# Graph attention on one core: the next tile's transposes come ahead of the output product, and the softmax runs two tiles ahead

## The chip, the cores and the metric

The kernel runs on one core of one Trainium2 chip. The metric is the device time of one execution in microseconds (us); lower is better. A tile here is 128 tokens, one per partition.

## The reference, cut to what matters

The program computes two layers of a graph transformer on 2048 tokens of width 512. The change touches only the output half of the first layer's multi-head attention. All tokens belong to graph 0, and `num_graphs` is 32, so attention is computed in 32 groups of 64 tokens, with 8 heads of 64.

```python
attn = jnp.einsum('bnhd,bmhd->bnmh', q, k) * scale
attn = attn.at[b_idx, loc_src, loc_dst].add(eb)
attn = jax.nn.softmax(attn, axis=2)
out = jnp.einsum('bnmh,bmhd->bnhd', attn, v).reshape(n_total, hid)
return out @ Wo + bo
...
x = x + _L0_gnn_ref(xn, batch0, edge_index, edge_attr_16, ...) + _L0_mix_ref(...)
```

The scores with their edge terms already lie in `G.BIAS` when this stage begins; the result of the linear attention (`_L0_mix_ref`) is read back from memory as `mix`.

## The kernel before, in words

The stage is the function `graph_attention`, between two barriers of all engines. It goes over 16 tiles of 128 tokens (two graphs of 64 tokens each). Each engine has its own written-out queue, and semaphores order the engines against each other. For tile t:

- DVE, `scores(t)`: the row maximum per head (`top`, L1196) and scores minus maximum into `s` (L1200). `s` has two buffers.
- ACT, `exponentials(t)`: two exponentials (L1251), one for each graph of the tile, into `prob`, which has two buffers; `prob` of the other graph's columns stays zero.
- PE, `turned(t)`: 8 transposes of `prob` into `psP` (L1282), two PSUM buffers of four heads.
- ACT, `transposed(t)`: two copies of `psP` into `probT` (L1258), one buffer.
- PE, `values(t)`: 8 products of `probT` with the values `v` into `psO` (L1293), with a column of ones that gives the sum of a row. The trace counts 16 instructions for them.
- DVE, `weighed(t)`: reciprocal of the sums (L1206) and two multiplications into `o` (L1212).
- PE, `heads(t)`: 4 transposes of `o` into `psT` (L1302).
- ACT, `output(t)`: copy of `psT` to `oTh`, the rounded part (L1264). DVE, `rest_o(t)`: the rest `oTl` (L1218).
- PE, `outputs(t)`: 12 products of 512 columns with Wo, itself split into `woh` and `wol` (L1313, L1316), into `psY`.
- DVE, `residual(t)`: adds `psY` to `X` (L1223), and `stats(t)`: the layer norm's statistics of the new tile (L244).

POOL adds `mix` to `X` (L1190) as the loads land. SP loads `mix` and `v` and writes `G.adj` to memory; once in two tiles it waits for `o_done`, the end of a tile's `values`.

The order of the queues before: PE runs `turned(t)`, `values(t)`, `outputs(t-1)`, `heads(t)`. DVE runs `scores(t+1)`, `weighed(t)`, `residual(t-1)`, `rest_o(t)`, `stats(t-1)`. ACT runs `transposed(t)`, `exponentials(t+1)`, `output(t)`. An engine takes its queue in order, so a wait holds up all that stands behind it. The waits that the argument needs are these:


- `scores(t)` waits for `p_ready`, `exponentials(t-2)` done; `exponentials(t)` waits for `s_ready`, `scores(t)` done.
- `turned(t)` waits for both exponentials of t, and for the copies of t-1 that free `psP`.
- `transposed(t)` waits for `t_done` (`turned(t)`) and for `o_done` of `values(t-1)`, which frees `probT`; `values(t)` waits for `pT_ready` of `transposed(t)` and for `o_ready` of `weighed(t-1)`.
- `weighed(t)` waits for `o_done` of `values(t)`; `heads(t)` for `weighed(t)`; `output(t)` for `heads(t)`; `rest_o(t)` for `output(t)`; `outputs(t)` for `output(t)`, `rest_o(t)` and `residual(t-1)`; `residual(t)` for `outputs(t)`.

Of the kernel before, what the change touches and what calls it, by code (L numbers as in the profile page):

```python
# [21 lines left out]
ACT = mybir.ActivationFunctionType  # L22
# [6 lines left out]
NT = N_TOK // P  # L29
# [1106 lines left out]
def graph_attention(nc, G, W):  # L1136


    with Phase(nc, "attn") as ph:
        v = W.v  # L1140
        v.append(ph.sb("v1", [P, 2, HEADS, VW]))
        woh, wol = (ph.sb(n, [P, DC, D], F32R) for n in ("woh", "wol"))
# [16 lines left out]
        S = type("Sems", (), dict(zip(names, ph.sems(*names))))  # L1159
# [5 lines left out]
        @block.sync  # L1165
        def _(sp):
            def load(t):
                n = slice(t * D, (t + 1) * D)
                if t >= RING:
                    sp.wait_ge(S.x_biased, t - RING + 1 + BASE)  # L1170
                sp.dma_start(mix[:, t % RING], G.mix_dram[:, n]).then_inc(mix_in[t % RING], 16)
            for t in range(RING - 1):
                load(t)
            for t in range(NT):
                if t + RING - 1 < NT:
                    load(t + RING - 1)
                if t % 2 == 0 and t < NT - 2:
                    if t:
                        sp.wait_ge(S.o_done, t + BASE)
                    W.load_values(sp, G, t // 2 + 1, v_in[(t // 2 + 1) % 2])  # L1180
                sp.dma_start(G.adj_dram[:, t * PIECE:(t + 1) * PIECE], G.adj[:, t * PIECE:(t + 1) * PIECE]
                             ).then_inc(S.adj_out, 16)
            sp.wait_ge(S.adj_out, 16 * NT + BASE)
# [8 lines left out]
        @block.vector  # L1192
        def _(dve):
            def scores(t, j):
                heads = G.BIAS[:, t * D:(t + 1) * D].rearrange("p (m h) -> p h m", h=HEADS)
                dve.tensor_reduce(top[:, j], heads, AX.X, ALU.max).then_inc(S.top_ready, 1)  # L1196
                if t >= 2:
                    dve.wait_ge(S.p_ready, 2 * (t - 1) + BASE)
                dve.wait_ge(S.top_ready, t + 1 + BASE)
                dve.tensor_tensor(s[:, j], heads, top[:, j].unsqueeze(2).to_broadcast([P, HEADS, GRAPH]),  # L1200
                                  ALU.subtract).then_inc(S.s_ready, 1)

            def weighed(t):
                sums = psO[:, :, 0:4 * VW].rearrange("p r (h d) -> p r h d", h=4)
                dve.wait_ge(S.o_done, t + 1 + BASE)
                dve.reciprocal(rsum[:, :].rearrange("p (r h) -> p r h", r=2),  # L1206
                               sums[:, :, :, DH]).then_inc(S.rsum_ready, 1)
                dve.wait_ge(S.rsum_ready, t + 1 + BASE)
                if t:
                    dve.wait_ge(S.oT_done, t + BASE)  # L1210
                for r in range(2):
                    dve.tensor_tensor(o[:, 4 * r:4 * r + 4], sums[:, r, :, 0:DH],  # L1212
                                      rsum[:, 4 * r:4 * r + 4].unsqueeze(2).to_broadcast([P, 4, DH]),
                                      ALU.mult).then_inc(S.o_ready, 1)

            def rest_o(t):
                dve.wait_ge(S.oT_hi, t + 1 + BASE)
                dve.tensor_tensor(oTl[:, :, :], psT[:, :, :], oTh[:, :, :], ALU.subtract).then_inc(S.oT_lo, 1)  # L1218

            def residual(t):  # L1220
                dve.wait_ge(S.y_done, t + 1 + BASE)
                dve.wait_ge(S.x_biased, t + 1 + BASE)
                dve.tensor_tensor(G.X[:, t], G.X[:, t], psY[:, :], ALU.add).then_inc(S.x_ready, 1)  # L1223

            def stats(t):
                dve.wait_ge(S.x_ready, t + 1 + BASE)
                tile_stats(dve, G, t).then_inc(S.stats, 1)
            scores(0, 0)
            dve.wait_ge(S.w_hi, 1 + BASE)
            dve.tensor_tensor(wol[:, :, :], W.wo[:, :, :], woh[:, :, :], ALU.subtract).then_inc(S.w_lo, 1)  # L1230
            for t in range(NT):
                if t + 1 < NT:
                    scores(t + 1, (t + 1) % 2)
                weighed(t)
                if t:
                    residual(t - 1)
                rest_o(t)
                if t:
                    stats(t - 1)
            residual(NT - 1)  # L1240
            stats(NT - 1)

        @block.scalar
        def _(act):
            def exponentials(t, j):
                act.wait_ge(S.s_ready, t + 1 + BASE)
                if t >= 2:
                    act.wait_ge(S.t_done, (t - 1) * 2 + BASE)
                for g in range(2):
                    h = slice(g * GRAPH, (g + 1) * GRAPH)  # L1250
                    act.activation(prob[h, j, :, h], s[h, j], ACT.Exp).then_inc(S.p_ready, 1)  # L1251

            def transposed(t):
                for r in range(2):
                    act.wait_ge(S.t_done, t * 2 + r + 1 + BASE)
                    if r == 0 and t:
                        act.wait_ge(S.o_done, t + BASE)
                    act.activation(probT[:, r], psP[r][:, :, :], ACT.Copy).then_inc(S.pT_ready, 1)  # L1258

            def output(t):  # L1260
                act.wait_ge(S.oT_done, t + 1 + BASE)
                if t:
                    act.wait_ge(S.y_done, t + BASE)
                act.activation(oTh[:, :, :], psT[:, :, :], ACT.Copy).then_inc(S.oT_hi, 1)  # L1264
            act.activation(woh[:, :, :], W.wo[:, :, :], ACT.Copy).then_inc(S.w_hi, 1)
            act.wait_ge(S.prob_zero, 1 + BASE)
            exponentials(0, 0)
            for t in range(NT):
                transposed(t)
                if t + 1 < NT:  # L1270
                    exponentials(t + 1, (t + 1) % 2)
                output(t)

        @block.tensor
        def _(pe):
            def turned(t):
                pe.wait_ge(S.p_ready, (t + 1) * 2 + BASE)
                for r in range(2):
                    if t:
                        pe.wait_ge(S.pT_ready, (t - 1) * 2 + r + 1 + BASE)  # L1280
                    for h in range(4):
                        mm = pe.transpose(psP[r][:, h], prob[:, t % 2, 4 * r + h], G.ident[:, :])  # L1282
                    mm.then_inc(S.t_done, 1)

            def values(t):
                if t:
                    pe.wait_ge(S.o_ready, t * 2 + BASE)
                if t % 2 == 0 and t:
                    pe.wait_ge(v_in[t // 2 % 2], 16 * ((t // 2 + 1) // 2) + BASE)
                for r in range(2):  # L1290
                    pe.wait_ge(S.pT_ready, t * 2 + r + 1 + BASE)
                    for h in range(4):
                        mm = pe.matmul(psO[:, r, h * VW:(h + 1) * VW], probT[:, r, h],  # L1293
                                       v[t // 2 % 2][:, t % 2, 4 * r + h], start=True, stop=True)
                mm.then_inc(S.o_done, 1)

            def heads(t):
                pe.wait_ge(S.o_ready, t * 2 + 2 + BASE)
                if t:
                    pe.wait_ge(S.oT_lo, t + BASE)  # L1300
                for c in range(DC):
                    mm = pe.transpose(psT[:, c], o[:, 2 * c:2 * c + 2].rearrange("p h d -> p (h d)"), G.ident[:, :])  # L1302
                mm.then_inc(S.oT_done, 1)

            def outputs(t):
                pe.wait_ge(S.oT_hi, t + 1 + BASE)
                if t == 0:
                    pe.wait_ge(S.w_lo, 1 + BASE)
                else:
                    pe.wait_ge(S.x_ready, t + BASE)  # L1310
                for c in range(DC):
                    for i, a in enumerate((woh, wol)):
                        pe.matmul(psY[:, :], oTh[:, c], a[:, c], start=(c + i == 0), stop=False)  # L1313
                pe.wait_ge(S.oT_lo, t + 1 + BASE)
                for c in range(DC):
                    mm = pe.matmul(psY[:, :], oTl[:, c], woh[:, c], start=False, stop=(c == DC - 1))  # L1316
                mm.then_inc(S.y_done, 1)
            for t in range(NT):
                turned(t)
                values(t)  # L1320
                if t:
                    outputs(t - 1)
                heads(t)
            outputs(NT - 1)


# [2148 lines left out]
```

## Time and profile before

| what | us |
|---|---|
| median of three executions | 2680.94 (2680.63 to 2685.64) |
| the profiled execution | 2686.56 |
| its span from the first to the last instruction | 2684.8 |
| the stage of the change, first to last instruction | 780.8 to 899.9 |
| PE busy in the whole span | 2286.9 (85%) |
| DVE busy | 1624.4 (61%) |
| ACT busy | 1142.0 (43%) |

Views used: the timeline (instructions in order of time), the busy time and granted clock of short windows, and the release that the timeline puts behind each wait. PE is the matmul part of TensorE, PEld its weight loads. A matmul's end is modelled, so the starts of successive PE rows are the safer reading. A granted clock of 1.00 is 2.4 GHz and 0.50 is 1.2 GHz.

### The profile page before, as it was taken

To read this page: it belongs to the slowest core of one execution; us is meant where nothing else is said; L and a number is where in the kernel's file an instruction comes from. 1 tells how busy PE (TensorE), PEld (TensorE's weight loads), DVE (VectorE), ACT (ScalarE), POOL (GpSimd) and SP (SyncE) were. 2 spreads that over 40 slices of the span, in tenths; PEclk is the share of its full clock that TensorE was granted. 3 is DMA by queue.
4 is the path that set the end of the run, shared out by engine and by line. 5 is a ranking of instruction groups with operands and counts; after the bars stand their busy time and mean duration, and the time that the engine had idled before them with its cause. 6 is when DMAs were issued, how large, how long until landed. Compare 5 with 4: busy or idle time off the path is not lost. (4 is left out here: it accounts for less than half of the span.)

```text
span 2684.8 us, 42304 instructions
## 1 busy us (share of the span) xinstructions
PE 2286.9 (85%) x14187; PEld 1872.3 (70%) x14187; DVE 1624.4 (61%) x2728; ACT 1142.0 (43%) x2516; POOL 1011.0 (38%) x1124
## 2 busy tenths in 40 slices
PE   5699896989879639999999959898998896897885
PEld 4698785555558438999999747787896575586771
DVE  6544483999978346666666465665212485545765
ACT  3211213999964226666666412111323221424650
POOL 0677776777762022322233141000000064305655
PEclk9799897999989869999999979899899898898995
DMA  7211554122124122314144142211200111213646
GB/s 245 82 52 36 178 188 171 49 67 71 46 91 161 69 94 94 130 57 175 50 153 153 40 159 68 59 49 31 76 25 4 61 32 30 81 32 118 193 135 196
DMA packets 110426, 255.25 MB, mean 95 GB/s; under 512 B 36856, under 2 KB 41720, under 8 KB 107712
## 3 DMA queue, kind: packets, MB, share of 16 engines
q1 hardware_dynamic: 72768, 160.60, 17.5%
q0 software_dynamic: 37232, 90.62, 10.9%
q8 instruction: 80, 1.31, 0.2%
q10 hardware_dynamic: 272, 2.10, 0.2%
q14 instruction: 74, 0.61, 0.1%
HBM read 248.06 MB, written 83.82 MB: 124 GB/s over the span
## 5 line engine op out<-in xcount | busy, mean ns | idle before, releaser
L2922 POOL DMA_INDIRECT rec_dram<-rec,rec_place x256 | 272.1, 1063 | 88.5 <-issue 82.5
L1966 PE MATMUL expertsA__psH<-expertsA__xh,expertsA__w1h 128*128 128x256 f32 x736 | 208.4, 283 | 9.5 <-DVE expertsA__w1l L1906 7.1
L1966 PE MATMUL expertsA__psH<-expertsA__xh,expertsA__w1l 128*128 128x256 f32 x736 | 207.4, 282 | 0.0
L1966 PE MATMUL expertsA__psH<-expertsA__xl,expertsA__w1h 128*128 128x256 f32 x736 | 207.3, 282 | 0.0
L839 DVE TENSOR_SCALAR graph_cols<-graph_number,graph_rec 128x512 f16<-128x512 f16 x384 | 194.3, 545 | 0.0
L894 PE MATMUL graph_psA<-graph_cols,graph_row 128*128 128x512 f16 x384 | 116.2, 384 | 57.3 <-DVE graph_cols L839 57.3
L1978 PE MATMUL expertsA__psY<-expertsA__w2h,expertsA__hh 128*128 128x512 f32 x368 | 148.1, 403 | 5.9 <-issue 5.9
L1966 PEld LDWEIGHTS expertsA__psH<-expertsA__xh,expertsA__w1h 128*128 128x128 f32 x736 | 140.2, 191 | 11.1 <-issue 7.3
L1978 PE MATMUL expertsA__psY<-expertsA__w2h,expertsA__hl 128*128 128x512 f32 x368 | 146.0, 397 | 0.0
L1978 PE MATMUL expertsA__psY<-expertsA__w2l,expertsA__hh 128*128 128x512 f32 x368 | 146.0, 397 | 0.0
L1864 ACT ACTIVATE expertsA__w2h<-expertsA__w 128x1024 fp32r<-128x1024 f32 x92 | 89.8, 1048 | 125.0 <-PE expertsA__psY L1978 125.0
L1809 POOL DMA_INDIRECT expertsA__b<-in_A_b,A_owner x23 | 22.1, 961 | 317.0 <-DVE expertsA__y L1925 316.4
L1966 PEld LDWEIGHTS expertsA__psH<-expertsA__xl,expertsA__w1h 128*128 128x128 f32 x736 | 139.9, 190 | 1.0
L1966 PEld LDWEIGHTS expertsA__psH<-expertsA__xh,expertsA__w1l 128*128 128x128 f32 x736 | 140.3, 191 | 0.0
L900 PEld LDWEIGHTS graph_psB<-graph_bias,graph_row 128*128 128x128 f32 x768 | 114.6, 193 | 34.1 <-ACT graph_sums L803 9.7
L1932 DVE TENSOR_TENSOR expertsA__hl<-expertsA__raw,expertsA__hh 128x256 fp32r<-128x256 f32 x184 | 74.1, 422 | 104.8 <-ACT expertsA__hh L1883 102.6
L850 DVE TENSOR_TENSOR graph_adj<-graph_adj,graph_psA 128x512 f32 x192 | 129.5, 674 | 4.8 <-PE graph_psB L900 3.7
L791 ACT ACTIVATE graph_far<-iota,graph_rec 128x128 f32<-128x128 f32 x384 | 130.6, 390 | 0.0
L759 POOL TENSOR_TENSOR graph_bias<-graph_hot,graph_rec 128x256 f32<-128x256 f16 x192 | 125.0, 651 | 9.9 <-DVE graph_hot L835 9.9
L773 POOL TENSOR_TENSOR BIAS<-BIAS,graph_sums 128x128 f32 x192 | 93.4, 486 | 78.0 <-ACT graph_sums L803 74.0
L900 PE MATMUL graph_psB<-graph_bias,graph_row 128*128 128x128 f32 x768 | 120.9, 280 | 0.0
L1879 ACT ACTIVATE expertsA__raw<-expertsA__psH,expertsA__b 128x256 f32<-128x256 f32 x184 | 84.1, 469 | 66.9 <-PE expertsA__psH L1966 64.5
(650 smaller groups left out, 7099.2 us busy)
## 6 DMA issues: line engine op xcount, KB each, us to landing
ys_dram<-expertsA__y SPq DMA_DIRECT2D x23, 512.0 KB, 2.9
ys_dram<-expertsB__y SPq DMA_DIRECT2D x23, 512.0 KB, 2.9
adj_dram<-graph_adj SPq DMA_DIRECT2D x16, 512.0 KB, 5.4
nmean_adj<-adj_dram SPq DMA_DIRECT2D x16, 512.0 KB, 3.6
av_dram<-aproj_av SPq DMA_DIRECT2D x8, 528.0 KB, 3.1
attn_v<-av_dram SPq DMA_DIRECT2D x8, 528.0 KB, 4.2
sort_owner<-key_dram SPq DMA_DIRECT2D x2, 2048.0 KB, 17.6
X<-in_x SPq DMA_DIRECT2D x1, 4096.0 KB, 33.3
```

The lines of the kernel that those rows point to most:

```text
L759: pool.tensor_tensor(bias[:, n], hot[:, u, c:c + 2].unsqueeze(3).to_broadcast([P, 2, 16, HEADS]), rec[:, u, c:c + 2, 0:HEADS].unsqueeze(2) ...
L773: pool.tensor_tensor(a, a, sums[:, g % 2], ALU.add).then_inc(S.bias_added, 1)
L791: act.activation(far[:, g % 2, i], G.iota512[:, 0:P], ACT.Abs, scale=-1.0, bias=rec[:, u, c + i, 8:9]).then_inc(S.far_ready, 1)
L839: dve.tensor_scalar(cols[:, n, i], number16[:, :], rec[:, u, c + i, 9:10], None, ALU.is_equal).then_inc(S.cols_ready, 1)
L850: dve.tensor_tensor(a, a, psA[g % RING][:, :].rearrange("p (t c) -> p t c", t=NT), ALU.add).then_inc(S.adj_added, 1)
L894: pe.matmul(psA[n][:, :], row16[:, n, i], cols[:, n, i], start=(i == 0), stop=(i == 1))
L900: mm = pe.matmul(psB[g % 2][:, 0:BCOLS], row[:, n, i], bias[:, n, i].rearrange("p r h -> p (r h)"), start=(i == 0), stop=(i == 1))
L1864: act.activation(w2h[:, n], w2[:, n], ACT.Copy).then_inc(S.w2_hi, 1)
L1879: act.activation(raw[:, f % RAW], psH[(u * FC + f) % RING][:, 0:BLK], ACT.Gelu, bias=b1[:, u, f:f + 1]).then_inc(S.gelu_done, 1)
L1966: mm = pe.matmul(psH[(u * FC + f) % RING][:, 0:BLK], a[:, c, n], b[:, c], start=(c + k == 0), stop=(c == DC - 1 and k == 2))
L1978: mm = pe.matmul(psY[j][:, :], a[:, u, f, j * P:(j + 1) * P], b[:, n], start=(f + k == 0), stop=(f == FC - 1 and k == 2))
L2922: pool.indirect_dma_start(out=G.rec_dram, out_offset=bass.IndirectOffsetOnAxis(ap=G.rec_place[:, j:j + 1], axis=0), in_=G.rec[:, j], in_of ...
```

## The change

On PE, `turned(t+1)` is issued right behind `values(t)` and ahead of `outputs(t-1)`; `turned(0)` stands ahead of the loop. On DVE, `scores(1)` is computed ahead of the loop, and in the loop `scores(t+2)` comes behind `weighed(t)` where `scores(t+1)` came ahead of it. On ACT, the split of Wo (`woh`) moves behind `exponentials(0)`, `exponentials(1)` and `transposed(0)` stand ahead of the loop, and a turn of the loop is `exponentials(t+2)`, `transposed(t+1)`, `output(t)`. No instruction is added or removed, and no wait is changed. The queues of SP and POOL are as they were.

```diff
@@ DVE
             scores(0, 0)
+            scores(1, 1)
             dve.wait_ge(S.w_hi, 1 + BASE)
             dve.tensor_tensor(wol[:, :, :], W.wo[:, :, :], woh[:, :, :], ALU.subtract).then_inc(S.w_lo, 1)
             for t in range(NT):
-                if t + 1 < NT:
-                    scores(t + 1, (t + 1) % 2)
                 weighed(t)
+                if t + 2 < NT:
+                    scores(t + 2, t % 2)
                 if t:
                     residual(t - 1)
                 rest_o(t)
@@ ACT
-            act.activation(woh[:, :, :], W.wo[:, :, :], ACT.Copy).then_inc(S.w_hi, 1)
             act.wait_ge(S.prob_zero, 1 + BASE)
             exponentials(0, 0)
+            act.activation(woh[:, :, :], W.wo[:, :, :], ACT.Copy).then_inc(S.w_hi, 1)
+            exponentials(1, 1)
+            transposed(0)
             for t in range(NT):
-                transposed(t)
+                if t + 2 < NT:
+                    exponentials(t + 2, t % 2)
                 if t + 1 < NT:
-                    exponentials(t + 1, (t + 1) % 2)
+                    transposed(t + 1)
                 output(t)
@@ PE
+            turned(0)
             for t in range(NT):
-                turned(t)
                 values(t)
+                if t + 1 < NT:
+                    turned(t + 1)
                 if t:
                     outputs(t - 1)
                 heads(t)
```

The opening of the stage on ACT before, with what follows of the loop (`prob` is written by the exponentials, `probT` by the copies of the transposes, `oTh` by the copy of `heads`):

```order
L1265 ACTIVATE attn_woh<-attn_wo 128x2048
L1251 ACTIVATE attn_prob<-attn_s 64x8x64 x2
L1258 ACTIVATE attn_probT<-attn_psP 128x512 x2
L1251 ACTIVATE attn_prob<-attn_s 64x8x64 x2
L1264 ACTIVATE attn_oTh<-attn_psT 128x512
L1258 ACTIVATE attn_probT<-attn_psP 128x512 x2
L1251 ACTIVATE attn_prob<-attn_s 64x8x64 x2
```

The same place on ACT in the changed kernel:

```order
L1252 ACTIVATE attn_prob<-attn_s 64x8x64 x2
L1268 ACTIVATE attn_woh<-attn_wo 128x2048
L1252 ACTIVATE attn_prob<-attn_s 64x8x64 x2
L1259 ACTIVATE attn_probT<-attn_psP 128x512 x2
L1252 ACTIVATE attn_prob<-attn_s 64x8x64 x2
L1259 ACTIVATE attn_probT<-attn_psP 128x512 x2
L1265 ACTIVATE attn_oTh<-attn_psT 128x512
L1252 ACTIVATE attn_prob<-attn_s 64x8x64 x2
```

In the changed queue every pair of exponentials for the tile after next stands ahead of the copies `probT` of the next tile; before, the copies of a tile stood ahead of the exponentials of the next. The split `woh` now stands between the first two pairs of exponentials.

DVE in a turn of the loop before, from one tile's `scores` to the next tile's:

```order
L1196 TENSOR_REDUCE attn_top<-BIAS 128x8
L1200 TENSOR_TENSOR attn_s<-BIAS,attn_top 128x512
L1206 RECIPROCAL attn_rsum<-attn_psO 128x8
L1212 TENSOR_TENSOR attn_o<-attn_psO,attn_rsum 128x256 x2
L1223 TENSOR_TENSOR X<-X,attn_psY 128x512
L1218 TENSOR_TENSOR attn_oTl<-attn_psT,attn_oTh 128x512
L244 BN_STATS bn<-X 128x6
L1196 TENSOR_REDUCE attn_top<-BIAS 128x8
L1200 TENSOR_TENSOR attn_s<-BIAS,attn_top 128x512
```

DVE in the changed kernel, from one tile's `weighed` to the next tile's:

```order
L1206 RECIPROCAL attn_rsum<-attn_psO 128x8
L1212 TENSOR_TENSOR attn_o<-attn_psO,attn_rsum 128x256 x2
L1196 TENSOR_REDUCE attn_top<-BIAS 128x8
L1200 TENSOR_TENSOR attn_s<-BIAS,attn_top 128x512
L1223 TENSOR_TENSOR X<-X,attn_psY 128x512
L1218 TENSOR_TENSOR attn_oTl<-attn_psT,attn_oTh 128x512
L244 BN_STATS bn<-X 128x6
L1206 RECIPROCAL attn_rsum<-attn_psO 128x8
```

The maximum and the subtraction of a tile now stand behind the multiplications of `weighed`, where before they stood ahead of the reciprocal.

## Rows read from the trace of the kernel before

**Rows 1.** Timeline of PE, one turn: start us, us, engine, line, operation, count [idle before <-releaser].

```profile
838.74 0.48 PE L1313 MATMUL attn_psY<-attn_woh,attn_oTh 128*128 128x512 f32 x1
...
841.63 0.60 PE L1302 MATMUL attn_psT<-ident,attn_o 128*128 128x128 f32 x4
...
842.07 1.04 PE L1282 MATMUL attn_psP<-ident,attn_prob 128*128 128x128 f32 x8
...
843.50 1.97 PE L1293 MATMUL attn_psO<-attn_v,attn_probT 128*128 128x66 f32 x16 [0.39 <-ACT attn_probT L1258]
...
845.27 0.48 PE L1313 MATMUL attn_psY<-attn_woh,attn_oTh 128*128 128x512 f32 x1
```

**Rows 2.** Timeline of DVE in the same turn.

```profile
837.57 1.06 DVE L1196 TENSOR_REDUCE attn_top<-BIAS 128x8 f32<-128x512 f32 x1
...
838.73 1.20 DVE L1200 TENSOR_TENSOR attn_s<-BIAS,attn_top 128x512 f32<-128x512 f32 x1
...
839.86 0.20 DVE L1206 RECIPROCAL attn_rsum<-attn_psO 128x8 f32<-128x8 f32 x1
...
840.09 0.76 DVE L1212 TENSOR_TENSOR attn_o<-attn_psO,attn_rsum 128x256 f32<-128x256 f32 x2
...
842.89 0.69 DVE L1218 TENSOR_TENSOR attn_oTl<-attn_psT,attn_oTh 128x512 fp32r<-128x512 f32 x1 [0.38 <-ACT attn_oTh L1264]
...
843.50 0.68 DVE L244 BATCH_NORM_STATS2 bn<-X 128x6 f32<-128x512 f32 x1
...
844.10 1.06 DVE L1196 TENSOR_REDUCE attn_top<-BIAS 128x8 f32<-128x512 f32 x1
```

**Rows 3.** Timeline of ACT in the same turn.

```profile
839.97 1.28 ACT L1251 ACTIVATE attn_prob<-attn_s 64x512 f32<-64x512 f32 x2 [2.67 <-DVE attn_s L1200]
...
842.26 0.60 ACT L1264 ACTIVATE attn_oTh<-attn_psT 128x512 fp32r<-128x512 f32 x1 [1.01 <-PE attn_psT L1302]
...
842.76 1.08 ACT L1258 ACTIVATE attn_probT<-attn_psP 128x512 f32<-128x512 f32 x2
```

**Rows 4.** Timeline, the last tile's values on PE and its reciprocal on DVE.

```profile
889.41 1.97 PE L1293 MATMUL attn_psO<-attn_v,attn_probT 128*128 128x66 f32 x16 [0.39 <-ACT attn_probT L1258]
...
891.42 0.21 DVE L1206 RECIPROCAL attn_rsum<-attn_psO 128x8 f32<-128x8 f32 x1 [1.32 <-PE attn_psO L1293]
```

**Rows 5.** Timeline of the stage's start, PE, ACT and DVE.

```profile
780.82 1.91 ACT L1265 ACTIVATE attn_woh<-attn_wo 128x2048 fp32r<-128x2048 f32 x1 [5.58 <-PEq L164]
...
783.13 1.28 ACT L1251 ACTIVATE attn_prob<-attn_s 64x512 f32<-64x512 f32 x2 [0.40 <-DVE attn_s L1200]
...
786.27 3.68 PE L1293 MATMUL attn_psO<-attn_v,attn_probT 128*128 128x66 f32 x16
...
789.99 0.21 DVE L1206 RECIPROCAL attn_rsum<-attn_psO 128x8 f32<-128x8 f32 x1 [2.61 <-PE attn_psO L1293]
...
791.73 1.72 PEld L1282 LDWEIGHTS attn_psP<-ident,attn_prob 128*128 128x128 f32 x8
...
793.78 3.65 PE L1293 MATMUL attn_psO<-attn_v,attn_probT 128*128 128x66 f32 x16
...
797.19 0.77 PE L1313 MATMUL attn_psY<-attn_woh,attn_oTh 128*128 128x512 f32 x1
...
804.22 0.97 PE L1293 MATMUL attn_psO<-attn_v,attn_probT 128*128 128x66 f32 x7 [0.40 <-ACT attn_probT L1258]
```

**Rows 6.** Windows, PE only: us, PE busy (x instructions), PEclk, DMA share, GB/s.

```profile
800.00:802.00 2.00, 2.00 (x6) 0.50 0.97 380
802.00:804.00 2.00, 1.82 (x14) 0.95 1.03 413
```

**Rows 7.** Timeline, a subtraction on DVE that meets an addition on POOL.

```profile
858.14 1.29 POOL L1190 TENSOR_TENSOR X<-X,attn_mix 128x512 f32<-128x512 f32 x1 [9.34 <-DMA attn_mix<-mix_dram]
...
858.33 2.06 DVE L1200 TENSOR_TENSOR attn_s<-BIAS,attn_top 128x512 f32<-128x512 f32 x1
```

**Rows 8.** Window of a later stage, PE only, columns as in rows 6.

```profile
2500.00:2520.00 20.00, 16.47 (x109) 1.00 0.63 204
```

## The prediction

> **What bounds the kernel now.** I read the timeline first, PE's queue over one turn of the loop [rows 1]. The reader is to see five starts: the product with Wo at 838.74, the head transposes at 841.63, the transposes of `prob` at 842.07, `values` at 843.50, and the next product with Wo at 845.27, a turn of 6.53 us. Only one row in the turn has a wait: `values` stands 0.39 us idle until ACT's copy `probT`. The 4 head transposes take 0.44 from start to the next start, so the 8 of `prob` need 0.88 of the 1.43 us until `values`, and PE loses 0.55. The rest is work: 2.89 for the product, 0.44 for the head transposes, 0.88 for the transposes, 1.77 for `values`, together 5.98. PE sets the pace of this stage, with a hole of 0.55 per tile that comes from transposes and values standing next to each other.
>
> Then the same turn on DVE and ACT [rows 2, 3]. DVE runs ahead: its subtraction is done at 839.9, and the exponentials of the next tile at 841.3, before PE asks for them at 842.07. So the change aims at the right hole; the question is what the new orders of DVE and ACT do to each other.
>
> **The change on PE alone.** The transposes of t+1 go right behind `values(t)`, so their copies run under the 2.89 us product. That takes 0.55 off a turn. Everything PE waits for there is early: the exponentials of t+1 were issued a turn earlier.
>
> **The change on ACT and DVE.** The copies of t+1 now stand behind the exponentials of t+2 on ACT; these wait for `scores(t+2)`, which on DVE now stands behind `weighed(t)`, which waits for the end of `values(t)`. And `values(t+1)` waits for the copies. So there is a closed chain from `values(t)` to `values(t+1)`, and its length is a lower bound for a turn:
>
> - start of `values` to the reciprocal on DVE: 891.42 - 889.41 = 2.01 [rows 4]
> - reciprocal and multiplications: 0.23 to the first of these (839.86 to 840.09), 0.76 for the two, 0.99 [rows 2]
> - maximum to subtraction: 838.73 - 837.57 = 1.16 [rows 2]
> - subtraction to the first exponential on ACT: 839.97 - 838.73 = 1.24 [rows 2, 3]
> - two exponentials: 1.28 [rows 3]
> - first copy and the start of `values` behind it: 0.60 + (843.50 - 843.36) = 0.74 [rows 1, 3]
>
> The sum is 7.42. Before, the maximum, the subtraction and the exponentials of the next tile lay beside PE's product; now 3.68 us of them lie on the chain.
>
> There is a second one, which leaves PE out. ACT's `output(t)` stands behind the copies, DVE's `rest_o(t)` waits for it, and the next `weighed` stands behind `rest_o` and `stats`. From reciprocal to reciprocal: 0.99 + 1.16 + 1.24 + 1.28, then two copies at a spacing of 0.50 (842.26 to 842.76), 0.63 from the start of `output` to `rest_o` (842.26 to 842.89), 0.61 for this one and 0.60 for `stats` [rows 2, 3]. The sum is 7.51. `residual(t-1)` adds nothing: its product with Wo is through some 5.8 us after the start of `values(t)`, and `rest_o` comes after 8.
>
> In both sums I let each instruction end before the next starts. Successive instructions overlap by up to 0.10 here (the copies: 0.60 long, 0.50 apart), which could hold after the multiplications and after the exponentials too: the lower ends are 7.24 and 7.33. I take 7.45 for the longer, nearer its upper end, since all but two of the links carry a wait, where nothing can overlap. A turn of 7.45 against 6.55 is 0.90 more, and PE's hole grows to some 1.5 us.
>
> **The sum, from the stage's start.**
>
> - *First values.* `exponentials(0)` is as before at 783.13 [rows 5]. Behind it now come `woh` (1.91), `exponentials(1)` (1.28), and only then `transposed(0)`. `values(0)` starts at 783.13 + 1.28 + 1.91 + 1.28 + 0.74 = 788.34, where it was 786.27: **+2.1**. `scores(1)` is ready on DVE at about 783.1 + 1.16 + 1.24 = 785.5, before `exponentials(1)` at 786.3. `wol` starts when `woh` ends, at 786.3, and costs nothing: its first user is the product at about 802.
> - *Turn 0, at half clock.* Before, 786.27 to 793.78, 7.51. Now the chain, with 3.72 for `values` to the reciprocal (786.27 to 789.99) in place of 2.01: 3.72 + 5.41 = 9.13: **+1.6**.
> - *Turn 1.* Before, 793.78 to 804.22, 10.44. PE alone has 3.41 (`values`, 793.78 to 797.19), 1.75 (transposes, from 1.72 of weight loads) and 5.16 and 0.44 for the product and the head transposes (804.22 - 797.19 = 7.03, less the 0.44 and 1.43 that a turn at full clock has behind the product), if the clock again rises some 5 us after the first product: it was 0.50 until 802 and 0.95 from there [rows 5, 6]. That is 10.8, more than the chain at half clock: **+0.4**.
> - *Turns 2 to 13.* Before, the turns 2 to 14 took 889.41 - 804.22 = 85.19, 6.55 each [rows 4, 5]. Twelve turns at 7.45 give 89.4 against 78.6: **+10.8**.
> - *Turn 14.* No `exponentials(16)`, so PE's 5.98 against 6.55: **-0.6**. From `values(15)` on nothing changes.
> - *Meetings of DVE and POOL.* A subtraction that started under one of POOL's additions took 2.06 in place of 1.20 [rows 7]; it seems to wait for the addition's end (859.43) and take 0.96 from there. Before, PE's product hid that; on the chain it counts in full. Between none and three such meetings in the stage give 0 to 2.6; I take **+1.0**.
>
> SP's and POOL's queues are not moved. SP's wait on `o_done` comes two turns and more ahead of the values that it loads, and longer turns give it more room.
>
> Together +15.3. The profiled execution took 2686.56 and would take about 2702; the median of the runs shown is 5.6 lower, and on it the forecast is 2680.9 + 15.3 = **2696 us**. Its own range: both chains at their lower ends (12 turns by 0.12, 1.4), no meeting and 0.5 less at the start give 2693; the upper ends (0.7) and 1.6 more of meetings give 2699.
>
> **The rivals.**
>
> *PE's clock.* More holes for PE could keep the clock down, or let it fall. In a turn PE had work in all but 0.39 of 6.53 us [rows 1]; the same 6.14 in 7.45 are 82%. In a later stage PE is 16.47 of 20 us busy, also 82%, at a granted 1.00 [rows 8], which speaks against it. The Trainium skill, "TensorE: Matmul & The Clock Gate", section "A second HAM failure mode: psum-queue depth-cycling", says that frequent short idle times between groups of matmuls make the clock go back and forth between half and full; by that rule this change would lose more than its chain, and the later stage just named does not show it. In rows: at half clock a turn is PE's 3.41 + 1.75 + 5.2 + 0.9 = 11.3 us. If the rise comes one turn later, the cost is 3.9 more, 2700; if the clock stays down in all 12 turns it is 46 more, 2742. The rise itself is the likelier trouble: at half clock the chain fits beside PE's own work, so PE is as busy as before when it rises. I give 0.08 to a turn late or more.
>
> *The chain does not close, and PE's gain counts.* If DVE's maximum and subtraction started early, the exponentials of t+2 would be done before PE's transposes, and a turn would be PE's 5.98. That gives 13 x -0.57 = -7.4, -1.4 in turn 0, +0.4 and +2.1 at the start, so -6.3 and 2674.6, faster. It needs a chain under 6.55 to gain anything, 0.9 shorter than the rows give, and 1.5 shorter for all of it. For it speaks only that durations on the chain may overlap more than shown; against it that each link is a semaphore wait or the order of a queue, and that both excerpts of the queues show `prob` ahead of `probT` and `attn_top` behind `attn_o`. I give 0.04.
>
> *The chain closes, but is short.* If each of the eight links before `rest_o` were some 0.05 shorter than its rows, as they could be where the later instruction stands ready in its queue, turns of 7.05 give 12 x 0.50 = 6.0, with 2.1 + 1.6 + 0.4 - 0.6 for the start and turn 14: +9.5, 2690.4. I give 0.07.
>
> **How the numbers follow.** The forecast has 0.81. The range from 2689 to 2704 takes in the forecast's own, the short chain, and one turn late at half clock from the upper end (2699 + 3.9, with a little for the other terms). A measurement of this kernel can tell about 0.2% from no change, 5.4 us. Faster by more: 0.03, most of the unclosed chain. Within: 0.03, the rest of it and part of the short chain. Slower: 0.94.
>
> **What would show it.** In the changed kernel's profile the starts of `values` stand 7.3 to 7.5 apart from the third tile on, and 6.0 between the last two. The wait of PE's `values` for ACT's `probT` grows from the 0.39 us of a turn [rows 1] to some 1.3; ACT's exponentials wait for DVE's `attn_s`, and the copies follow them with no wait. DVE's `oTl` waits longest for ACT's `oTh`. The clock rises between 806 and 809. The first `values` starts at 788.3. It is wrong if `values` starts less than 6.6 apart, if the copies come ahead of the exponentials in time, or if the window of the stage shows half clock after 812.

## The result

Eight timed runs of each kernel, taken side by side on the chip: before 2687.1 us median (2680.6 to 2689.8), changed 2698.3 us (2693.9 to 2706.5). The ratio is 1.0048, 95% interval 1.0036 to 1.0061, so the change makes the kernel 10 to 16 us slower. The forecast was 2696, some 15 us more than before. It started from 2680.9, the median of three of these eight executions of the kernel before; from the median of the eight, 2687.1, the same 15.3 us would have given 2702.4. So the difference is the number to compare: 15.3 forecast, 10 to 16 measured, and part of the nearness of 2696 to 2698.3 is the choice of the start.

The changed kernel's profiled execution took 2699.06 us (span 2697.3), 12.5 more than the one of before. The stage itself, from the first maximum on DVE to the end of the last statistics, went from 780.84 to 899.89 before, 119.1 us, and goes from 778.97 to 912.37 in the changed kernel, 133.4 us. That is 14.3 us more; the rest of the program was 1.8 us shorter in this execution, and ahead of the stage, where the two kernels do the same, it was 1.9.

### The profile after

PE, DVE and ACT in one turn of the changed kernel (timeline; L1286 are the transposes, L1297 `values`, L1306 the head transposes, L1317 and L1320 the product with Wo):

```profile
850.90 1.97 PE L1297 MATMUL attn_psO<-attn_v,attn_probT 128*128 128x66 f32 x16 [1.49 <-ACT attn_probT L1259]
...
852.71 1.04 PE L1286 MATMUL attn_psP<-ident,attn_prob 128*128 128x128 f32 x8
852.97 0.19 DVE L1206 RECIPROCAL attn_rsum<-attn_psO 128x8 f32<-128x8 f32 x1
853.20 0.76 DVE L1212 TENSOR_TENSOR attn_o<-attn_psO,attn_rsum 128x256 f32<-128x256 f32 x2
...
853.87 1.18 DVE L1196 TENSOR_REDUCE attn_top<-BIAS 128x8 f32<-128x512 f32 x1
...
855.15 1.20 DVE L1200 TENSOR_TENSOR attn_s<-BIAS,attn_top 128x512 f32<-128x512 f32 x1
...
856.38 1.28 ACT L1252 ACTIVATE attn_prob<-attn_s 64x512 f32<-64x512 f32 x2 [4.65 <-DVE attn_s L1200]
856.39 0.60 PE L1306 MATMUL attn_psT<-ident,attn_o 128*128 128x128 f32 x4
...
857.68 1.09 ACT L1259 ACTIVATE attn_probT<-attn_psP 128x512 f32<-128x512 f32 x2
...
858.43 1.97 PE L1297 MATMUL attn_psO<-attn_v,attn_probT 128*128 128x66 f32 x16 [1.44 <-ACT attn_probT L1259]
858.66 0.60 ACT L1265 ACTIVATE attn_oTh<-attn_psT 128x512 fp32r<-128x512 f32 x1
859.29 0.69 DVE L1218 TENSOR_TENSOR attn_oTl<-attn_psT,attn_oTh 128x512 fp32r<-128x512 f32 x1 [2.02 <-ACT attn_oTh L1265]
859.90 0.68 DVE L244 BATCH_NORM_STATS2 bn<-X 128x6 f32<-128x512 f32 x1
...
860.50 0.19 DVE L1206 RECIPROCAL attn_rsum<-attn_psO 128x8 f32<-128x8 f32 x1
```

A turn is 858.43 - 850.90 = 7.53 us, where it was 6.53 [rows 1]. PE now waits 1.44 us for the copy `probT` in each turn, where it waited 0.39. Reading the chain forward from the reciprocal at 852.97: multiplications 853.20, maximum 853.87, subtraction 855.15, exponentials 856.38, copies 857.68, `output` 858.66, `rest_o` 859.29, statistics 859.90, and the next reciprocal at 860.50. From one reciprocal to the next it is 7.53 us, with no time between links but the waking over a semaphore. This reciprocal carries no wait: by the distance read in [rows 4], `psO` was ready at about 858.43 + 2.01 = 860.44, 0.06 earlier. Both chains of the prediction are thus as good as equally long, and the one without PE is the longer.

The waits from 790 to 915, from turn 0 on without the stage's first waits (who waited for whom: us in total, times, longest):

```profile
ACT attn_prob L1252 <- DVE attn_s L1200: 68.7, 14, 6.7
...
DVE attn_oTl L1218 <- ACT attn_oTh L1265: 24.0, 16, 2.9
...
PE attn_psO L1297 <- ACT attn_probT L1259: 16.3, 11, 3.0
```

ACT stands 4.65 us in a turn at the exponentials of t+2, until 856.38, while the 8 transposes of t+1 began at 852.71 and need about 1 us; that is the place where the order of a queue, and no data, holds the copies up. The run e1 below tests it.

PE's clock is the second thing to see (windows: us, PE busy, granted clock, DMA share, GB/s):

```profile
812.00:814.00 2.00, 1.18 (x11) 1.00 0.00 0
814.00:816.00 2.00, 2.00 (x12) 0.51 0.00 0
816.00:818.00 2.00, 2.00 (x9) 0.64 0.77 108
818.00:820.00 2.00, 2.00 (x10) 1.00 1.01 397
...
838.00:840.00 2.00, 2.00 (x9) 0.50 0.00 0
...
876.00:878.00 2.00, 2.00 (x9) 0.50 0.72 180
```

Before, the clock stayed at 1.00 from 804 to the stage's end. In the changed kernel it went down to 0.50 three times, for some 3 us each, at 814, 838 and 876. The turn of the first dip took 7.95 us; those of the other two 7.52 and 7.52.

### The profile page after: what moved, and what is told of

It is laid out like the page before. It is cut to its first block and busy times, and to the rows that moved or that the text cites. A ratio compares the mean times of both kernels' runs of the same rounds, so it can differ in the third digit from the quotient of the medians.

```text
span 2697.3 us, 42299 instructions
## 1 busy us (share of the span) xinstructions
PE 2286.9 (85%) x14182; PEld 1874.9 (70%) x14187; DVE 1624.7 (60%) x2728; ACT 1142.4 (42%) x2516; POOL 1012.1 (38%) x1124
## 5 line engine op out<-in xcount | busy, mean ns | idle before, releaser
L900 PEld LDWEIGHTS graph_psB<-graph_bias,graph_row 128*128 128x128 f32 x768 | 113.9, 192 | 33.9 <-ACT graph_sums L803 9.7
```

The costliest lines, as they stand in the source:

```text
L900: mm = pe.matmul(psB[g % 2][:, 0:BCOLS], row[:, n, i], bias[:, n, i].rearrange("p r h -> p (r h)"), start=(i == 0), stop=(i == 1))
```

## The experiments

Turns are counted by the starts of `values`: turn t goes from tile t to t+1. The stage's time is read as above. All whole-kernel times stand beside runs of the kernel before on the same chip.

| kernel | stage us | turn 0 | turn 1 | mean of turns 2 to 13 | turn 14 | ratio to before (95%) |
|---|---|---|---|---|---|---|
| before | 119.1 | 7.51 | 10.44 | 6.56 | 6.53 | |
| before, profiled again | 116.2 | 7.51 | 7.10 | 6.59 | 6.53 | |
| changed | 133.4 | 9.20 | 9.80 | 7.56 | 5.93 | 1.0048 (1.0036 to 1.0061) |
| changed, profiled again | 134.1 | 9.36 | 9.04 | 7.53 | 7.53 | |
| e1, ACT's copies first | 113.9 | 6.04 | 6.81 | 6.41 | 6.46 | 0.9976 (0.9963 to 0.9989) |
| e2, DVE's scores first | 114.9 | 6.03 | 6.40 | 6.57 | 5.94 | 0.9994 (0.9984 to 1.0004) |
| e3, PE's part undone | 134.5 | 9.00 | 10.44 | 7.57 | 6.47 | 1.0061 (1.0045 to 1.0077) |
| e4, both swaps | 108.6 | 6.34 | 8.26 | 5.92 | 5.87 | 0.9957 (0.9944 to 0.9970) |
| e5, PE's part alone | 190.4 | 7.50 | 12.37 | 11.93 | 11.41 | one run, 72 us more |
| e6, before with added work | 117.5 | 7.52 | 7.03 | 6.67 | 6.50 | 0.9987 (0.9972 to 1.0002) |
| e7, changed with added work | 146.2 | 9.51 | 9.87 | 8.56 | 5.83 | 1.0075 (1.0046 to 1.0105) |
| e8, split of Wo first | 134.0 | 9.70 | 9.89 | 7.61 | 5.93 | 1.0047 (1.0028 to 1.0066) |

### Cutting the chain at ACT: e1

```diff
             for t in range(NT):
-                if t + 2 < NT:
-                    exponentials(t + 2, t % 2)
                 if t + 1 < NT:
                     transposed(t + 1)
+                if t + 2 < NT:
+                    exponentials(t + 2, t % 2)
                 output(t)
```

> The changed kernel with one pair of calls swapped on ACT: transposed(t+1) ahead of exponentials(t+2). Theory (closed chain through ACT's queue): values(t+1) no longer waits for the exponentials of t+2, a turn falls from 7.53 us to between 6.0 and 6.55 (the remaining chain without the two copies, reciprocal to reciprocal through exponentials, output and rest_o, is 7.53 - 0.98 = 6.55), the stage takes 118 to 121 us against 133.4 changed and 119.1 before, and the whole is within 3 us of the kernel before. Rival 1 (the new order on PE costs the time): turns stay at 7.5. Rival 2 (the later split of Wo and the dips of PE's clock cost it): turns stay above 7.3.

One pair of calls turns the change from slower than before into slightly faster than before: turns of 6.41, and a whole that is 0.1% to 0.4% under the kernel before. The stage, 113.9 us, is shorter than was expected, by its start: turns 0 and 1 take 12.85 us together, where the two profiles of before have 17.95 and 14.61. The turns of 6.45 that remain are the rest of the second chain, as its length forecast (6.55). PE now waits for the exponentials, not the copies:

```profile
842.25 1.09 PE L1286 MATMUL attn_psP<-ident,attn_prob 128*128 128x128 f32 x8 [0.39 <-ACT attn_prob L1252]
```

### Cutting it at DVE: e2

```diff
             for t in range(NT):
-                weighed(t)
                 if t + 2 < NT:
                     scores(t + 2, t % 2)
+                weighed(t)
                 if t:
                     residual(t - 1)
```

> The changed kernel with one pair of calls swapped on DVE: scores(t+2) ahead of weighed(t), ACT's order left as changed. Theory: the chain is cut at another link, since scores(t+2) no longer waits for the end of values(t); a turn is 6.4 to 6.6 us (DVE's and ACT's orders still tie output(t) behind the copies), the stage 119 to 122 us, the whole within 3 us of the kernel before. Rival 1 (PE's order) and a rival that blames ACT's order whatever DVE does: turns stay at 7.5.

Turns of 6.57 as expected, no difference to before in the whole (0.9994). The stage, 114.9 us, is shorter than the 119 to 122 expected, again by turns 0 and 1, 12.43 us together. The copies still stand behind the exponentials on ACT here, so the order on ACT is no cost by itself: it needs DVE's order to close the chain. Either link, taken out alone, ends the loss.

### PE's part undone: e3

```diff
-            turned(0)
             for t in range(NT):
+                turned(t)
                 values(t)
-                if t + 1 < NT:
-                    turned(t + 1)
                 if t:
                     outputs(t - 1)
```

> The changed kernel with PE's queue as before (turned(t) directly ahead of values(t)), ACT and DVE as changed. Theory: the chain does not pass the transposes, so a turn stays at 7.4 to 7.6 us and the stage at 133 to 134; the whole is 11 to 15 us above the kernel before. Rival 1 (PE's new order costs): turns return to 6.5 and the whole to that of before.

Turns of 7.57, the whole 1.0061. In turns 2 to 13 of the changed kernel the new place of the transposes neither costs nor gains anything that shows: DVE and ACT set the pace. Only in turn 14, where no exponentials of a later tile are left, does it count: 6.47 us here, 5.93 in the changed kernel. This and the two runs above settle where the time went.

### Both swaps, and the split of Wo at the start: e4

```diff
@@ DVE
             for t in range(NT):
-                weighed(t)
                 if t + 2 < NT:
                     scores(t + 2, t % 2)
+                weighed(t)
@@ ACT
+            act.activation(woh[:, :, :], W.wo[:, :, :], ACT.Copy).then_inc(S.w_hi, 1)
             act.wait_ge(S.prob_zero, 1 + BASE)
             exponentials(0, 0)
-            act.activation(woh[:, :, :], W.wo[:, :, :], ACT.Copy).then_inc(S.w_hi, 1)
             exponentials(1, 1)
             transposed(0)
             for t in range(NT):
-                if t + 2 < NT:
-                    exponentials(t + 2, t % 2)
                 if t + 1 < NT:
                     transposed(t + 1)
+                if t + 2 < NT:
+                    exponentials(t + 2, t % 2)
```

> The changed kernel with both swaps (scores(t+2) ahead of weighed(t) on DVE, transposed(t+1) ahead of exponentials(t+2) on ACT) and the split of Wo back at the start of ACT's queue. Theory: nothing but PE's own work is left in a turn, 2.89 + 0.44 + 0.88 + 1.77 = 5.98 us, the stage takes 112 to 114 us, 5 to 7 less than before, so the ratio to the kernel before is 0.9974 to 0.9981. Rival (PE's hole of 0.55 us was filled only on paper, and another wait takes its place): turns of 6.4 us and more, no change against before.

This version beats both kernels: 2673.2 us against 2682.0 on the same chip, 0.9957 (0.9944 to 0.9970). PE's rows in one turn, none with a wait:

```profile
838.06 1.90 PE L1297 MATMUL attn_psO<-attn_v,attn_probT 128*128 128x66 f32 x16
...
839.79 1.04 PE L1286 MATMUL attn_psP<-ident,attn_prob 128*128 128x128 f32 x8
...
842.54 1.10 PE L1320 MATMUL attn_psY<-attn_woh,attn_oTl 128*128 128x512 f32 x4
843.50 0.66 PE L1306 MATMUL attn_psT<-ident,attn_o 128*128 128x128 f32 x4
...
843.99 1.90 PE L1297 MATMUL attn_psO<-attn_v,attn_probT 128*128 128x66 f32 x16
```

The turn is PE's own work, 5.93 us; 5.98 was worked out for it. PE's hole was a real price, and it is gone here. That the transposes' new place is what fills it is shown by turn 14 alone (e3 against the changed kernel); no run has both swaps without it. The stage lost more than the 5 to 7 us expected, and the whole 0.43% where 0.19% to 0.26% was expected. Of the 10.4 us that the stage is shorter than in the first profile of before, twelve turns at 0.64 make 7.7, and turns 0, 1 and 14 make 4.0, less 1.3 for the later first values (6.7 us after the stage's start against 5.4). Part of the 4.0 is the moment at which the clock rose (below); against the second profile of before, 116.2 us, the stage is 7.6 shorter.

### PE's part alone: e5

```diff
+            turned(0)
             for t in range(NT):
-                turned(t)
                 values(t)
+                if t + 1 < NT:
+                    turned(t + 1)
                 if t:
                     outputs(t - 1)
```

> The kernel before with the PE part of the change alone: turned(0) ahead of the loop, turned(t+1) between values(t) and outputs(t-1); ACT and DVE as before. Theory: PE's order can only pay if ACT's copies of t+1 are not queued behind output(t). Here they are: values(t+1) waits for transposed(t+1), which stands behind output(t), which waits for heads(t), which stands behind the product with Wo; exponentials(t+1) on ACT come behind the copies of t, and turned(t+1) waits for them, so the product waits too. A turn is 9 to 10.5 us at full clock, the stage 155 to 170 us, 35 to 50 more than before. Rival (the transposes ahead of the product are a gain by themselves, whatever ACT does): turns of 6.0 to 6.5.

The direction holds and the size was too low: turns of 11.4 and 12.5 in place of 9 to 10.5, the stage 71 us longer. The timeline shows the two waits that were expected, and slower transposes, which were not:

```profile
882.27 1.97 PE L1293 MATMUL attn_psO<-attn_v,attn_probT 128*128 128x66 f32 x16 [1.27 <-ACT attn_probT L1258]
...
886.47 1.88 PE L1282 MATMUL attn_psP<-ident,attn_prob 128*128 128x128 f32 x8 [2.23 <-ACT attn_prob L1251]
```

The transposes of the same 8 blocks take 1.88 us here where they took 1.04 [rows 1]: with 3.5 us idle in two pieces per turn, PE's clock falls to half in every turn from 2 on and rises again in each. How much of the excess over the expected turn that makes was not tried. A transpose that is issued early makes the product with Wo behind it wait for the softmax.

### Work added to the scores: e6 and e7

The same edit in the kernel before and in the changed one:

```diff
         top = ph.sb("top", [P, 2, HEADS])
+        spare = ph.sb("spare", [P, HEADS // 2])
@@ scores(t, j)
                 heads = G.BIAS[:, t * D:(t + 1) * D].rearrange("p (m h) -> p h m", h=HEADS)
+                dve.tensor_reduce(spare[:, :], heads[:, 0:HEADS // 2], AX.X, ALU.max)
                 dve.tensor_reduce(top[:, j], heads, AX.X, ALU.max).then_inc(S.top_ready, 1)
```

> The kernel before with one more maximum over four heads (64 elements each, about 0.55 to 0.65 us, result not used) at the head of scores(t) on DVE, 16 in all. Theory: DVE's scores are off the path before, so a turn stays at 6.5 to 6.6 us and the stage grows by under 1.5 us, at its start. Rival (DVE's and POOL's shared access or DVE's total is what bounds the stage): 0.5 more per turn, 8 us in all.

> The changed kernel with the same added maximum at the head of scores(t). Theory: in the changed order the whole of it lies on the closed chain, so a turn grows from 7.53 by the time of the instruction, to 8.05 to 8.2 us, over 13 turns and turn 0, and the stage by 7 to 10 us against 133.4. Rival (the lost time is PE's, not the chain's): turns stay at 7.5.

The added instruction takes 0.59 to 0.65 us and puts off the next by 0.51 to 0.57. In the kernel before, its 16 instances, 8.3 us of DVE's queue, cost a turn 0.07 to 0.11 us on the mean and leave the whole unchanged (0.9987). Even that is not spread over all turns: seven of the twelve take 6.51 to 6.53 as before, and the five of 6.76 to 7.19 are those in which the subtraction met an addition of POOL (1.57 to 2.00 us in place of 1.2). In the changed kernel the turns at full clock grow to 7.99, by 0.46, a little less than the 8.05 to 8.2 expected. So the same work is hidden in one order and on the path in the other. The stage grew by 12.8 us, more than the 7 to 10 expected, since every second turn took 9.1: with 2 us idle in a turn at full clock, PE's clock fell for some 6 us in each second turn, and there the product takes too long at half clock to fit.

```profile
838.00:840.00 2.00, 1.11 (x9) 0.93 0.05 8
840.00:842.00 2.00, 2.00 (x11) 0.50 0.00 0
842.00:844.00 2.00, 2.00 (x10) 0.50 0.60 70
844.00:846.00 2.00, 2.00 (x6) 0.50 0.94 358
846.00:848.00 2.00, 2.00 (x11) 0.87 1.03 414
```

### The split of Wo: e8

```diff
+            act.activation(woh[:, :, :], W.wo[:, :, :], ACT.Copy).then_inc(S.w_hi, 1)
             act.wait_ge(S.prob_zero, 1 + BASE)
             exponentials(0, 0)
-            act.activation(woh[:, :, :], W.wo[:, :, :], ACT.Copy).then_inc(S.w_hi, 1)
             exponentials(1, 1)
```

> The changed kernel with the split of Wo back at the start of ACT's queue, all else as changed. Theory: the first values start some 1.3 to 1.9 us earlier from the stage's start, the turns from 2 on stay at 7.5, and the stage is 131 to 133 us. Rival 2 (the moved split is what costs the time): the stage returns to 119 to 122 us.

The first `values` starts 6.7 us after the stage's start in place of 7.35, only 0.6 earlier where 1.3 to 1.9 was expected: ACT's `exponentials(1)` now waits 1.18 us for DVE's subtraction. The turns without a fall of the clock stay at 7.5. The stage is 134.0 all the same, above what was expected: turn 0 took 9.70, and two of the four turns with a dip of the clock 7.89 and 8.27. Turn 0 shows the meeting of DVE and POOL that the prediction put a price on:

```profile
793.02 1.26 POOL L1190 TENSOR_TENSOR X<-X,attn_mix 128x512 f32<-128x512 f32 x1 [0.62 <-DMA attn_mix<-mix_dram]
793.33 1.80 DVE L1200 TENSOR_TENSOR attn_s<-BIAS,attn_top 128x512 f32<-128x512 f32 x1
...
795.16 1.28 ACT L1252 ACTIVATE attn_prob<-attn_s 64x512 f32<-64x512 f32 x2 [7.22 <-DVE attn_s L1200]
```

The rival that blames the moved split is out.

### Each kernel once more, unedited: e9 and e10

> The kernel before, profiled once more, to see how far the moment at which PE's clock rises in the stage moves between executions of one kernel. If it is set by what PE does, the clock rises some 21 us after the stage's start again, and turn 1 takes 10.4 us; if it moves by chance, turn 1 lies anywhere from 6.5 to 10.5 us, and up to 4 us of a stage's time in a single profile say nothing about a kernel.

> The changed kernel, profiled once more. Theory: turns 2 to 13 take 7.5 us again, and dips of the clock to half come again in some of them, at other places; a dip adds 0 to 0.6 us to its turn, since PE's idle time of 1.5 us takes up most of it. Turn 1 is between 9 and 11 us, wherever the clock rises, since the chain at half clock (9.2 us) holds it.

The kernel before, unchanged, had its clock rise some 14 us after the stage's start (0.81 in the window 798 to 800, stage from 784.7), where it was 21 in the first profile, and turn 1 took 7.10 in place of 10.44. So the moment moves between executions of one kernel, and a stage of one profile is uncertain by some 3 us. In the changed kernel turn 1 took 9.04, held by the chain. Dips came again, at 830, 867 and 905. The last fell into turn 14, the one turn in which PE has no idle time, and cost it 1.60 us (7.53 against 5.93), more than the 0 to 0.6 expected of a dip:

```profile
902.00:904.00 2.00, 1.43 (x13) 1.00 0.00 0
904.00:906.00 2.00, 2.00 (x14) 0.62 0.03 8
906.00:908.00 2.00, 2.00 (x6) 0.53 0.00 0
908.00:910.00 2.00, 2.00 (x12) 1.00 0.00 0
```

## Why the prediction was right, step by step

| term | forecast us | measured us |
|---|---|---|
| first `values`, from the stage's start | +2.1 | 7.35 - 5.43 = +1.9 |
| turn 0 | +1.6 | 9.20 - 7.51 = +1.7 |
| turn 1 | +0.4 | 9.80 - 10.44 = -0.6 |
| turns 2 to 13 | +10.8 | 90.72 - 12 x 6.55 = +12.1 |
| turn 14 | -0.6 | 5.93 - 6.53 = -0.6 |
| meetings of DVE and POOL | +1.0 | in the turns above |
| stage | +15.3 | +14.3 |

- *The closed chain.* Right, and shown by e1 and e2, which cut it at either end, by e3, which takes out PE's part and changes nothing in turns 2 to 13, and by e7 beside e6. The longer chain was put at 7.51 with each link at its full row, and I took 7.45; it is 7.53. The multiplications did give back 0.09 (853.20 to 853.87 in place of 0.76), but the maximum behind them then took 1.28 to the subtraction where 1.16 was read [rows 2]. The links after the exponentials came as read. Twelve turns at 0.08 more than I took, and 0.4 for the dips, make the 1.3 by which this term was low; the +1.0 that did not come and a turn 1 of -0.6 in place of +0.4 made up for it, so the stage's total came nearer than its terms, which is luck.
- *Turns 0 and 1.* Turn 0 holds a short meeting: its subtraction took 1.30 under an addition of POOL, and 1.46 in the second profile, whose turn 0 is 9.36. The term of turn 1 was sized from one moment of the clock's rise, and its expectation of +0.4 means little. Against the second profile of before the same turn costs +2.7, or +1.9 by the second profile of the changed kernel.
- *DVE and POOL.* In turns 2 to 13 none of the 12 subtractions met an addition in the way that was priced; the longest took 1.21. So most of the +1.0 had nothing to stand for here, and e8's turn 0 shows that it can come. The prediction also said that before PE's product hid such a meeting. It hid most of it: in the two profiles of before, one turn with a meeting took 6.53 (a subtraction of 1.83) and five took 6.62 to 6.88 (1.97 to 2.22), the others from turn 2 on 6.52 to 6.54.
- *PE's hole.* Turn 14, e2's turn 14 and e4 give 5.87 to 5.94, against 5.98 worked out. Right, and the gain was there to have.
- *The clock.* This is the point where my reading was too easy. The prediction named half clock in the stage after 812 as a sign that it is wrong, and the profile shows half clock at 814, 838 and 876. So in this one point it was wrong, though the price was small. I took a later stage with the same share of busy time [rows 8] as evidence that the clock would stay, and gave 0.08 to a late rise alone. The rise was not late, but the clock then fell three times in each profile of the changed kernel (twice in e3, four times in e8), and never in the two of before behind the rise. The dips cost 0.4 us in the first profile and 1.6 in the second, since in most turns PE's idle time of 1.44 us takes up a slower product. Within this stage the falls go with the longest idle time of a turn: none at 0.39 (before), some at 1.3 to 1.5 (changed, e3, e8), one in every second turn at 2 (e7), one in every turn at 1.3 and 2.2 (e5, from turn 2 on). The idle time's length alone does not tell either. In the kernel before, the later stage of [rows 8] has 19 idle times of 1.08 to 1.63 us, one in about every 8 us, PE is busy 84% of the time, and the granted clock is 1.00 throughout:

```profile
2494.28 0.38 PE L1966 MATMUL expertsB__psH<-expertsB__xh,expertsB__w1h 128*128 128x256 f32 x1 [1.63 <-DVE expertsB__w1l L1906]
...
2442.00:2614.00 172.00, 144.07 (x929) 1.00 0.54 169
```

  The changed kernel's trace has the same there (1.09 to 1.65 us, 1.00). The Trainium skill, "TensorE: Matmul & The Clock Gate", section "A second HAM failure mode: psum-queue depth-cycling", says that frequent short idle times between groups of matmuls make the clock go back and forth; the falls in this stage agree with it, the later stage does not. What else sets the two stages apart for the clock stays open.
- *The rivals on the faster side.* The chain closed, and at 7.53 it was not short, so neither came true. The signs came as named, with two a little over: from turn 2 to 13 `values` starts 7.47 to 7.55 apart (7.95 once, with the first dip) where 7.3 to 7.5 was named, and waits 1.44 for `probT` where 1.3 was.

## What to carry to other kernels

When work is moved ahead in several queues at once, follow one tile round all of them and add up the links, orders of a queue included: here exponentials of a tile two ahead stood in front of the copies of the next, and depended through DVE's order on the tile just being computed. In this kernel it paid to put what the bottleneck waits for first in each queue, and what looks further ahead behind it: the same idea with two pairs of calls swapped and the split of Wo back at the start (which changed nothing by itself, e8) gained 0.4% where it had lost 0.5%. A gain that was read rightly off the bottleneck engine (0.55 us a turn) says nothing until the other engines' new orders have been read too.

## What the runs showed of the hardware

- PE's clock fell to half in the middle of a busy stage with no idle time over 1.5 us from turn 2 on (after, at 814, 838 and 876), and stayed there for some 3 us. With idle times of 2 us it fell in every second turn for some 6 us (e7). In a later stage it stayed at 1.00 for 172 us with idle times of up to 1.63 us, so neither this length nor the busy share explains a fall. What a fall cost went with the idle time that the turn had left: 0 to 0.7 us in a turn with 1.3 to 1.5 us idle (the turns of after, e3 and e8 that hold a fall took 7.50 to 8.27), 1.6 in the one with none.
- The rise of the clock at the start of the same stage moved from 14 to 21 us after the stage's start between two executions of one kernel, and with it the stage by 2.9 us. In e2 PE's last idle time ended at 785.66 and the clock rose in the window from 792 to 794 (0.82); in the first profile of before, PE was without idle time from 791 on and the clock rose only at 802. In the second profile of before, PE's last idle time ended at 794.86 and the clock rose in the window from 798 to 800 (0.81). What decides within this span stays open.
- The same maximum on DVE takes 1.06 us after `stats` [rows 2]. Right after the two multiplications it takes 1.15 to 1.20 in nine of the changed kernel's fourteen turns that have one, and 1.08 in the five others, all of which lie where PE's clock was at half (790.95, 800.12, 816.31, 838.84, 876.48). The second profile of the changed kernel shows the same split (1.17 to 1.20, and 1.08 to 1.10 at half clock). So its time goes with PE's clock too, and not only with the instruction ahead of it; why was not tried.
